# Update gate of a GRU step: one weight load for both parts of h, with the two sums added on VectorE

### What does this kernel compute?

```python
gi = x @ W_ih + b_ih
gh = h @ W_hh + b_hh
r = sigmoid(i_r + h_r)
z = sigmoid(i_z + h_z)
n = tanh(i_n + r * h_n)
h_new = (1.0 - z) * n + z * h
```

### Which lines change?

From slot 88 on, Z has two sums per slot, one for each part of h. The high weights are loaded once and multiplied with both parts in one matmul; the low weights with the high part go into the first sum. Four of the twelve Z matmuls, each with its weight load, are gone. VectorE adds the two sums into `z_sum` ahead of its `n_sum` scan, and ScalarE's sigmoid of Z reads `z_sum`. The order on TensorE becomes R high part, Z low weights, R low part, Z both parts, N low weights, N both parts. Before slot 88 the order and the count are as they were, and Z writes two copies of its sums in place of four. Each refill of eight slots of Z also clears the second sums, in the later slots.

```diff
+SUMMED = BLOCK_AT[0]
...
+        z_sum = sb("z_sum", [P, 8], F32)
...
-        Z = bZ[:, 0:RING * 8].rearrange("p (s c b) -> p s c b", s=RING, c=NC)
+        Z = bZ[:, 0:RING * 16].rearrange("p (s e c b) -> p s e c b", s=RING, e=2, c=NC)
...
+            def wide_z(slot, c, parts):
+                ap = bZ[:, :].rearrange("p (w s e r) -> p w s e r", w=2, s=RING, e=2)
+                return ap[:, :, slot, parts, NB * c:NB * c + NB]
+
+            def update(slot, wts, parts):
+
+                for c in range(NC):
+                    for k in range(NC):
+                        for wt in wts:
+                            h = h16[:, parts, 12 * k + 2:12 * k + 12:3]
+                            h = h.rearrange("p (w b) -> p w b", w=1).broadcast_to([P, 2, NB]) if parts == 0 or parts == 1 else \
+                                h.rearrange("p (w e) b -> p w e b", w=1).broadcast_to([P, 2, 2, NB])
+                            mm = e.matmul(wide_z(slot, c, 0 if parts == 0 or parts == 1 else parts),
+                                          wt[:, k, D + c * P:D + (c + 1) * P], h, start=False, stop=False, skip_group_check=True)
+                return mm
...
                 gate(bR, slot, 0, (whh_hi, whh_lo), 0)
-                candidate(lambda c: N[:, slot, c, :, 0], whh_lo, 0)
+                if n >= SUMMED:
+                    update(slot, (whh_lo,), 0)
+                else:
+                    candidate(lambda c: N[:, slot, c, :, 0], whh_lo, 0)
                 e.wait_ge(S["h_lo"], n + 1)
                 gate(bR, slot, 0, (whh_hi,), 1).then_inc(S["r_ready"], 1)
+                if n >= SUMMED:
+                    update(slot, (whh_hi,), slice(0, 2)).then_inc(S["z_ready"], 1)
+                    candidate(lambda c: N[:, slot, c, :, 0], whh_lo, 0)
                 candidate(lambda c: N[:, slot, c, :, 0:2].rearrange("p b e -> p e b"), whh_hi, slice(0, 2)).then_inc(S["n_ready"], 1)
-                gate(bZ, slot, 1, (whh_hi, whh_lo), 0)
-                gate(bZ, slot, 1, (whh_hi,), 1).then_inc(S["z_ready"], 1)
+                if n < SUMMED:
+                    update(slot, (whh_hi, whh_lo), 0)
+                    update(slot, (whh_hi,), 1).then_inc(S["z_ready"], 1)
...
-                e.wait_ge(S["z_ready"], n)
-                e.activation(h_mul[:, :, 2], flat(Z[:, slot, :, :]), ACT.Sigmoid, scale=1 / WS).then_inc(S["z_done"], 1)
+                e.wait_ge(S["z_summed"] if t >= SUMMED else S["z_ready"], n - SUMMED if t >= SUMMED else n)
+                e.activation(h_mul[:, :, 2], z_sum[:, :] if t >= SUMMED else flat(Z[:, slot, 0]), ACT.Sigmoid,
+                             scale=1 / WS).then_inc(S["z_done"], 1)
...
-                return e.tensor_copy(Z[:, r:r + 8].rearrange("p s c b -> p s (c b)"), src[:, o:o + 8, 8:16])
+                if t + 8 > SUMMED + RING:
+                    e.memset(Z[:, r:r + 8, 1].rearrange("p s c b -> p s (c b)"), 0.0)
+                return e.tensor_copy(Z[:, r:r + 8, 0].rearrange("p s c b -> p s (c b)"), src[:, o:o + 8, 8:16])
...
+                if t >= SUMMED:
+                    e.wait_ge(S["z_ready"], n)
+                    e.tensor_reduce(z_sum[:, :], Z[:, slot].rearrange("p e c b -> p (c b) e"), X, ALU.add).then_inc(S["z_summed"], 1)
                 e.wait_ge(S["r_done"], n)
                 e.wait_ge(S["n_ready"], n)
```

More of the change, by code:

```diff
@@ L290, in adaln_kernel @@
             setup zero banks_set x_low ld_w0 ld_w1 ld_x0 b_scaled pw_set whh_high h0_high whh_split
-            r_ready n_ready z_ready r_done z_done n_summed n_done h_hi h_full h_lo hist_done
+            r_ready n_ready z_ready z_summed r_done z_done n_summed n_done h_hi h_full h_lo hist_done
             q_abs q_pe q_step q_tern
```

### What did one profiled run look like?

One profiled execution on the slowest core, in us unless ns is written; L12 is line 12 of the kernel. 1 busy time (PEld: TensorE's weight loads), 2 busy tenths in 40 slices (PEclk: granted clock), 3 DMA queues, 4 the chain that ended last, 5 costly groups with the idle time before them and its releaser, 6 DMA issues.

```text
span 621.8 us, 25485 instructions
## 1 busy us (share of the span) xinstructions
PE 564.3 (91%) x10539; PEld 517.4 (83%) x10540; DVE 403.0 (65%) x1705; ACT 263.1 (42%) x1177; POOL 258.6 (42%) x459
## 2 busy tenths in 40 slices
PE   7899986665679999999999999999999999799997
PEld 5798975554557999998899999998998998789996
DVE  4767646656634778666667776766676765665554
ACT  4455446444532454444334444444344443333332
POOL 0234236675760424624524146344341454533332
PEclk8655555555558999999899999979899999999999
DMA  8323323323210001000100010001000000000000
GB/s 322 129 92 117 104 96 103 88 86 102 63 36 3 3 4 37 4 3 3 36 4 20 3 37 4 4 3 36 3 3 29 3 4 2 1 1 19 1 1 17
DMA packets 12724, 25.25 MB, mean 41 GB/s; under 512 B 1984, under 2 KB 5184, under 8 KB 12480
## 3 DMA queue, kind: packets, MB, share of 16 engines
q1 hardware_dynamic: 12176, 22.83, 11.4%
q10 hardware_dynamic: 432, 0.79, 0.4%
HBM read 19.82 MB, written 3.80 MB: 38 GB/s over the span
## 4 chain that ended last, share of the span: by engine, by line
PE 73%; DVE 12%; ACT 6%; issue 4%; POOL 3%; DMA 1%; POOLq 0%; SPq 0%; DVEq 0%; ACTq 0%
PE bM L565 20%; PE bR L457 13%; PE bZ L457 11%; PE bO L592 9%; PE bN L465 7%; DVE h L847 4%; PE bM L439 2%; ACT steps L660 2%; DVE h L850 2%; ACT h_mul L657 1%; PE bC L575 1%; PE bA L513 1%; PE bO L439 1%; DMA wf<-in_w_ih 1%; PE bC L439 1%
## 5 line engine op out<-in xcount | busy, mean ns | idle before, releaser
L457 PE MATMUL bR<-h,whh_hi 128*128 128x16 f16 x2048 | 150.1, 175 | 43.3 <-DVE h L847 37.1
L457 PEld LDWEIGHTS bR<-h,whh_hi 128*128 128x128 f16 x2048 | 111.7, 99 | 70.7 <-DVE h L847 55.4
L1143 POOL TENSOR_TENSOR act_lo<-act,act_hi 128x256 fp32r<-128x256 f32 x100 | 74.2, 743 | 118.5 <-ACT act_hi L722 118.4
L655 ACT ACTIVATE n_mul<-bR 128x8 f32<-128x8 f32 x256 | 46.2, 181 | 171.7 <-PE bR L457 170.6
L457 PE MATMUL bZ<-h,whh_hi 128*128 128x16 f16 x2048 | 117.6, 172 | 0.0
L565 PE MATMUL bM<-xc_hi,w_hi 128*128 128x256 f32 x400 | 104.1, 299 | 5.1 <-DVE act L1007 5.0
L565 PE MATMUL bM<-xc_lo,w_hi 128*128 128x256 f32 x400 | 102.9, 294 | 0.1
L565 PE MATMUL bM<-xc_hi,w_lo 128*128 128x256 f32 x400 | 102.3, 295 | 0.0
L827 DVE TENSOR_TENSOR_SCAN n_sum<-n_mul,bN 128x24 f32<-128x24 f32 x256 | 51.3, 200 | 73.9 <-ACT n_mul L655 71.7
L847 DVE TENSOR_TENSOR_SCAN h<-h_mul,steps 128x24 f16<-128x24 f32 x256 | 62.5, 244 | 56.2 <-ACT steps L660 55.8
L457 PEld LDWEIGHTS bZ<-h,whh_hi 128*128 128x128 f16 x2048 | 98.7, 99 | 0.0
(11 more groups left out here) (201 smaller groups left out, 1248.8 us busy)
## 6 DMA issues: line engine op xcount, KB each, us to landing
stage<-in_w SPq DMA_DIRECT2D x37, 256.0 KB, 2.8
gi_scratch<-gis SPq DMA_DIRECT2D x7, 384.0 KB, 3.5
gi<-gi_scratch SPq DMA_DIRECT2D x7, 384.0 KB, 3.0
wgf<-in_wgT SPq DMA_DIRECT2D x1, 1408.0 KB, 10.3
xt<-in_xtok SPq DMA_DIRECT2D x8, 128.0 KB, 3.2
out<-x SPq DMA_DIRECT2D x8, 128.0 KB, 1.8
whf<-in_w_hh ACTq DMA_DIRECT2D x1, 768.0 KB, 4.6
wf<-in_w_ih SPq DMA_DIRECT2D x2, 384.0 KB, 6.7
```

The lines of the kernel that those rows point to most:

```text
L457: mm = e.matmul(wide(sums, slot, c), wt[:, k, g * D + c * P:g * D + (c + 1) * P], h16[:, part, 12 * k + 2:12 * k + 12:3].rearrange("p (w b ...
L655: e.activation(n_mul[:, :, 2], flat(R[:, slot, :, :]), ACT.Sigmoid, scale=1 / WS).then_inc(S["r_done"], 1)
L1143: e.tensor_tensor(act_lo[:, c % 2, :], act[:, c % 3, :], act_hi[:, c % 2, :].bitcast(F32), ALU.subtract).then_inc(S["m_lo"], 1)
```

### How fast was the old version?

| what | value |
|---|---|
| median of 3 runs | 620.68 us (618.07 to 624.24) |
| the profiled execution's own time, and its span | 623.57 us, 621.8 us |
| mean granted TensorE clock | 0.848 |
| PE busy, PEld busy | 564.3 us (91%), 517.4 us (83%) |
| DVE, ACT, POOL busy | 403.0 us (65%), 263.1 us (42%), 258.6 us (42%) |
| chain that ended last, by engine | PE 73%, DVE 12%, ACT 6%, issue 4% |
| 205 to 540 us (steps with experts): chain, three largest lines | PE bM L565 24.3%, PE bR L457 14.5%, PE bZ L457 13.2% |

### What happened to the run time?

Slower: a run takes 2.0% more time than it did.

The changed kernel takes 636.01 us (median of 4 runs, 631.22 to 640.23) against 622.46 us in the runs beside it (618.07 to 624.99). The ratio is 1.020, with a 95% interval of 1.0151 to 1.0249: it is slower. Its profiled execution took 635.61 us, with a span of 633.8 us.

A forecast was written before the change was run, and what follows sets the result against it. TensorE was taken to bound most steps from slot 88 on: 13.5 us gained, 4.5 us lost in loop-bound steps, some 2 us kept in steps turning loop-bound, leaving 7 us; 613.5 us, range 603 to 624.

The forecast's parts named there:

- The saving per step: On TensorE, from slot 88 on, four of twelve Z matmuls go at 26 ns each: 0.104 us less a step.
- What the saving is worth: About 130 TensorE-bound steps of the 168 give back 0.104 us each, 13.5 us.
- steps that turn loop-bound: Steps bound by the ScalarE and VectorE loop once TensorE finishes sooner; they keep some 2 us of the gain.
- The loop's mechanism: N comes last, then the n_sum scan and tanh: 0.12 us more in about 38 loop-bound steps, 4.5 us.
- The add: VectorE's new add, reading PSUM right ahead of the n_sum scan, takes about 0.15 to 0.2 us.
- The other side: VectorE's extra 0.2 us a step delays h in over half the slots, clock falls: about 630 us; slower 0.17.

### Why was the prediction wrong?

The forecast was 613.5 us, 603 to 624; it came out at 636.01 us, a ratio of 1.020 to the kernel before. The direction was wrong. Below, R, Z and N are the matmul groups of a step, the scan is VectorE's `n_sum`, which needs N, and a step's period runs from its first R matmul to the next step's.

**Main cause.** The add needs Z early, so N was moved behind Z on TensorE, and the scan, which needs N, starts later. With the four matmuls gone and no add (a part of z is left out), moving N behind Z took the time from 615.76 to 628.47 us, 12.7 us (11.5 us by the two ratios to the kernel before, 0.9897 and 1.0082). In undisturbed steps, in which VectorE is free when the scan's inputs arrive, the scan started 0.98 us after the first R matmul in place of 0.82 us. VectorE was idle ahead of the scan for much the same time in both kernels, but N ended that wait with N last (31.9 us, 60 times) and the sigmoid of R with N first (27.0 us, 57 times, and no wait for N). The order alone, with all twelve matmuls kept and no add, made the kernel slower than before by a ratio of 1.0233. The add itself comes on top of this.

**The saving per step: right in size.** Twelve Z matmuls at 26 ns were to become eight, 0.104 us less; the chain that ended last shows 0.21 us for Z's matmuls in a step after, in place of 0.31.

**What the saving is worth: the step that failed.** The forecast let about 130 steps of 168, those bound by TensorE, give back 0.104 us each, 13.5 us. It read off that TensorE rarely waits for h, and took that for slack in the loop. (Its some 19 us of waiting also counts matmuls and weight loads that wait side by side; the weight loads alone waited 13.7 us, 33 times.) The slack was small: before, the scan that writes h started, at the median, 0.42 us ahead of the next R matmul, and where TensorE waits for h that distance is 0.26 to 0.27 us, so 0.15 us were free. The change took 0.10 us from TensorE and added 0.15 us to the loop. Of 80 steps at full clock in both kernels in which VectorE had come in time before (its scan started within 0.91 us of the first R matmul), h came 0.153 us later, counted from the first R matmul, and the period changed by -0.005 us: the gain is gone. Steps in which h came at most 0.32 us ahead of the R matmul rose from 43 of 158 to 112 of 145. The forecast had put 2 us on steps that turn loop-bound, those in which the loop and not TensorE sets the period.

Even with no loop lengthened, the removal of the four matmuls alone, with N first as before and no add, gave 8.2 us (623.95 to 615.76; 6.4 us by the ratio), not the 13.5. In steps with VectorE in time it took 0.081 us off the period, in the others, where expert work holds up the scan, 0.011 us.

**The loop's mechanism: N named rightly, its price near, its reach too short.** N as the last group, with the scan and tanh behind it, is what the trace shows. The loop grew by 0.153 us in steps with VectorE in time and 0.138 us in the others; the forecast had 0.12. It applied that to 38 steps; h came over 0.05 us later in 124 of the 141 steps at full clock in both kernels. That the loop had waited last for Z before holds by 0.03 us only: with just the four matmuls removed, the sigmoid of Z came 0.10 us sooner in undisturbed steps (1.02 to 0.92 us), and h 0.03 us (1.34 to 1.31 us).

**The add: 0.15 to 0.2 us forecast, 168 ns listed, less of it on the loop.** Where nothing else held the scan, it started 81 ns after the add did. Putting the add back on the kernel that has the new order took the ratio from 1.0082 to 1.020. With an add on VectorE that nobody reads, h came as late as in the changed kernel (mean 1.62 us after the first R matmul; 1.60 us with no add), though the sigmoid of Z started 0.40 us sooner; in the loop the hand-over to ScalarE shows no cost, and VectorE's time a small one. Of the 9.5 us that the steps took longer with the add than without it, 140 steps at full clock in both kernels make 4.3 us, and steps with a lower clock in one of them 5.2 us. In 61 steps at full clock in which VectorE was late already, the whole change made the period 0.122 us longer. What the add costs in total is open: with the unread one the ratio was 1.0106, between the two and not clearly apart from either.

The Trainium skill, in "Perfetto Trace Analysis", section "Optimizing Scalar/DVE Operations", says of engines that aren't saturated but leave bubbles on others that it may help to break up their instructions so that work ends sooner. The trace agrees with the first half: VectorE was busy 257.66 of 350 us, and TensorE's weight loads still waited 31.8 us for its h. No run here broke an instruction up.

**The other side: its outcome named, its cause not.** The forecast named as the strongest counter-case that VectorE's extra time makes h come behind TensorE's work in over half of the slots and the clock falls now and then, at about 630 us, with 0.17 for slower. The outcome came about: 112 of 145 steps, and 20 steps with a clock of at most 0.97 against 7 before. The cause was another: with N behind Z and no add at all, it was 125 of 153 steps. Over the 165 steps compared, 141 pairs at full clock in both make 7.1 us of the 12.3 us, and pairs in which the clock differs 5.2 us. That less TensorE work as such lowers the clock is refuted: the kernel with the four matmuls removed, N first and no add has the changed kernel's TensorE work and 10 such steps, and was faster than before. What set off each fall was not tested.

### What carries over to other kernels?

In a recurrence, take a saving on the busiest engine only up to the slack of the loop: measure, step by step, how far ahead of its use the state is written, and subtract the distance that it has where the engine does wait. An engine that rarely waits can be a tenth of a microsecond from waiting always. When a change makes one operand need an extra operation, ask what had to move behind it: here the reordering that served the add cost more (12.7 us) than the matmuls had been worth (8.2 us).

### What did the runs show of the hardware that was not expected?

The add was listed with 168 ns on 16 columns in PSUM and, in the kernel whose add nobody reads, with 163 ns on 16 columns in SBUF. Where nothing else held the scan behind it, the scan started 81 and 76 ns after the add did. The Trainium skill, "Perfetto Trace Analysis", section "Optimizing Scalar/DVE Operations", gives VectorE about 60 ns of access overhead per instruction on SBUF and 125 ns on PSUM, as time that the engine is busy, and about twice that as listed latency. The trace doesn't show such a gap: 5 ns between the two, in the listed time and in the distance to the scan, in two kernels that are the same otherwise on VectorE. The measurement decides; by it, an operand of this size in SBUF would have saved 5 ns an add.

The granted clock fell to its lower level, half, in a microsecond that followed three in which TensorE was listed as busy for 0.96, 0.90 and 1.00. Windows of 1 us of the changed kernel:

```profile
363.00:364.00 1.00, 0.65 (x6) 0.44 (x4) 0.72 (x5) 0.58 (x3) 0.32 (x1) 1.00 0.00 0
364.00:365.00 1.00, 0.96 (x30) 0.96 (x31) 0.97 (x5) 0.24 (x2) 0.39 (x2) 1.00 0.07 16
365.00:366.00 1.00, 0.90 (x9) 0.69 (x9) 0.83 (x6) 0.53 (x3) 0.00 (x0) 1.00 0.00 0
366.00:367.00 1.00, 1.00 (x30) 1.00 (x31) 0.67 (x4) 0.51 (x3) 0.71 (x1) 1.00 0.03 8
367.00:368.00 1.00, 1.00 (x7) 1.00 (x6) 0.91 (x6) 0.92 (x5) 0.21 (x2) 0.51 0.00 0
```

The last figures are clock, DMA share and GB/s: the clock goes from 1.00 to 0.51 (1.2 GHz is half of 2.4) right after a microsecond in which TensorE was busy throughout, with 30 matmuls. A busy TensorE in the rows just ahead was no guard against it here; in the first row it had been idle for 0.35 us. What set the fall off is not shown.
